# A new order of work on all engines in the second attention of a transformer block, with merged vector operations and rotation on GpSimd

## The edit

In each unit one maximum and one subtraction run over both PSUM banks, where there were two of each, one for each bank. The next unit's mask matmuls wait for that one subtraction. For tiles 3 and 4 the product by the cosines and the two additions of the rotation go from VectorE to GpSimd (`pool_rotate`). ScalarE runs a one-column exponential and a one-column Silu ahead of the first real ones, so that the loads of their tables come earlier. Six zero matmuls (fillers, `spin`) stand ahead of the transposes of tile 3, and the fillers before transposes of probabilities are placed on their own (`pe_spin_p`). The lists of all four engines are written anew; below are the additions in the functions and the cores of the lists of TensorE and VectorE. On GpSimd the order becomes normalize(0), sin and rotate of tile 3, normalize(1), lo of tile 3, split_lo(4), split_lo(5), sin and rotate of tile 4, normalize(2).

```diff
@@ -1024,6 +1024,8 @@
             dve.wait_ge(self.v_done, i - 1)
         dve.tensor_tensor(self.qkv[s][:], self.qkv_ps(i), self.bias[:], ALU.add).then_inc(self.qkv_saved, 1)
+        if i in LATE:
+            return
         dve.wait_ge(self.qkv_saved, i + 1)
         cos = self.rope[:, i, 0, :].unsqueeze(1).to_broadcast([P, heads, HD])
         dve.tensor_tensor(self.by_cos[s][:].rearrange("p (h d) -> p h d", d=HD),
@@ -1046,6 +1048,19 @@
         for m in range(2):
             ins = pool.tensor_copy(self.v[:, i, m::2, m * HD:(m + 1) * HD], v[:, m::2])
         ins.then_inc(self.v_done, 1)
+    def pool_rotate(self, i):
+        pool, s, heads = self.nc.gpsimd, i % 2, self.QK // HD
+        cos = self.rope[:, i, 0, :].unsqueeze(1).to_broadcast([P, heads, HD])
+        pool.tensor_tensor(self.by_cos[s][:].rearrange("p (h d) -> p h d", d=HD),
+                           self.qkv[s][:, 0:self.QK].rearrange("p (h d) -> p h d", d=HD), cos, ALU.mult).then_inc(self.cos_done, 1)
+        pool.wait_ge(self.cos_done, i + 1)
+        pool.wait_ge(self.sin_done, i + 1)
+        pool.wait_ge(self.lo_done, i)
+        pool.tensor_tensor(self.q[:, i, :], self.by_cos[s][:, 0:D], self.by_sin[s][:, 0:D], ALU.add)
+        pool.tensor_tensor(self.k_rot[:].rearrange("p h d -> p (h d)"), self.by_cos[s][:, D:self.QK], self.by_sin[s][:, D:self.QK],
+                           ALU.add).then_inc(self.rot_done, 1)
     def dve_rotate(self, i):
         dve, s = self.nc.vector, i % 2
@@ -1121,6 +1136,7 @@
         self.probsT = [where.take(f"at_probsT{s}", [P, N, P]) for s, where in enumerate((xT_b, area))]
         self.vw = area.take("at_vw", [P, OWN_TILES, CHUNKS, KV_HEADS, VPAD])
         self.neg_max, self.sums, self.r_sum = (area.take(f"at_{name}", [P, N]) for name in ("neg_max", "sums", "r_sum"))
+        self.warm = area.take("at_warm", [P, 2])
         self.yT = area.take("at_yT", [P, self.RH, CHUNKS, CHUNK])
         self.s_ps, self.pT_ps, self.yT_ps, self.wo_ps, self.qT_ps = banks
         self.hi_ready, self.lo_ready, self.qT_ready, self.qT_saved = (
@@ -1197,10 +1213,19 @@
             act.wait_ge(self.o_ready, u - 1)
         act.copy(self.probsT[u % 2][0:KEYS], self.pT_ps[0:KEYS, :].rearrange("p (n t) -> p n t", t=P)).then_inc(self.pT_saved, 1)
+    def act_first_exp(self):
+        act, eps = self.nc.scalar, self.keep["eps"]
+        act.activation(self.warm[:, 0:1], eps[:, 0:1], ACT.Exp)
+    def act_first_silu(self):
+        act, eps = self.nc.scalar, self.keep["eps"]
+        act.activation(self.warm[:, 1:2], eps[:, 0:1], ACT.Silu)
     def act_exps(self, u):
         act, s = self.nc.scalar, u % self.RING
-        act.wait_ge(self.shift_ready, u * self.M + self.M)
+        act.wait_ge(self.shift_ready, u + 1)
         act.activation(self.probs[s][:], self.probs[s][:], ACT.Exp, scale=1.0 / math.sqrt(HD)).then_inc(self.e_ready, 1)
     def act_meta(self, j):
@@ -1226,22 +1251,23 @@
     def dve_max(self, u):
         dve = self.nc.vector
-        for m in range(self.M):
-            dve.wait_ge(self.s_ready, u * self.M + m + 1)
-            sc = self.s_ps[:, m, 0:CHUNKS * KEYS].rearrange("p (c k) -> p c k", k=KEYS)
-            dve.tensor_reduce(self.neg_max[:, self.blocks(m)], sc, AX.X, ALU.max, negate=True).then_inc(self.max_ready, 1)
+        dve.wait_ge(self.s_ready, (u + 1) * self.M)
+        dve.tensor_reduce(self.per_chunk(), self.scores(), AX.X, ALU.max, negate=True).then_inc(self.max_ready, 1)
+    def per_chunk(self):
+        return self.neg_max[:].rearrange("p (m c) -> p m c", m=self.M)
+    def scores(self):
+        return self.s_ps[:, :, 0:CHUNKS * KEYS].rearrange("p m (c k) -> p m c k", k=KEYS)
     def dve_subtract(self, u):
         dve, s = self.nc.vector, u % self.RING
         if u >= self.RING:
             dve.wait_ge(self.pT_ready, u - self.RING + 1)
-        for m in range(self.M):
-            dve.wait_ge(self.max_ready, u * self.M + m + 1)
-            sc = self.s_ps[:, m, 0:CHUNKS * KEYS].rearrange("p (c k) -> p c k", k=KEYS)
-            dve.tensor_tensor(self.probs[s][:, self.blocks(m), :], sc,
-                              self.neg_max[:, self.blocks(m)].unsqueeze(2).to_broadcast([P, CHUNKS, KEYS]),
-                              ALU.add).then_inc(self.shift_ready, 1)
+        dve.wait_ge(self.max_ready, u + 1)
+        dve.tensor_tensor(self.probs[s][:].rearrange("p (m c) k -> p m c k", m=self.M), self.scores(),
+                          self.per_chunk().unsqueeze(3).to_broadcast([P, self.M, CHUNKS, KEYS]), ALU.add).then_inc(self.shift_ready, 1)
     def dve_sum(self, u):
         dve, s = self.nc.vector, u % self.RING
@@ -1298,7 +1324,7 @@
         for m in range(M):
             if u >= 1:
-                pe.wait_ge(self.shift_ready, (u - 1) * M + m + 1)
+                pe.wait_ge(self.shift_ready, u)
             pe.matmul(self.s_ps[:, m, 0:CHUNKS * KEYS], self.keep["ident_bf"][:], mask, start=True, stop=False)
         pe.wait_ge(self.qT_saved, u + 1)
@@ -1311,13 +1337,18 @@
                 if c == CHUNKS - 1:
                     ins.then_inc(self.s_ready, 1)
-    def pe_transpose_p(self, u, zeros=0):
+    def pe_spin_p(self, u):
+        if u >= 1:
+            self.nc.tensor.wait_ge(self.pT_saved, u)
+        spin(self.nc.tensor, self.keep, self.pT_ps[:, 0:512], 2)
+    def pe_transpose_p(self, u):
         pe, s = self.nc.tensor, u % self.RING
         if u >= 1:
             pe.wait_ge(self.pT_saved, u)
-        spin(pe, self.keep, self.pT_ps[:, 0:512], zeros)
         pe.wait_ge(self.p_ready, u + 1)
         for n in range(self.N):
             ins = pe.transpose(self.pT_ps[0:KEYS, n * P:(n + 1) * P], self.probs[s][:, n, :], self.keep["ident"][:])
...
@@ -1770,38 +1792,45 @@
                 at.dve_subtract(0)
                 e1.dve_add_unit(END - 1)
                 proj.dve_normalize(LATE_A)
-                at.dve_max(1)
-                at.dve_subtract(1)
                 dve.wait_ge(f.x_added, END)
                 proj.dve_statistics(2, LATE[1:2])
                 at.dve_sum(0)
+                at.dve_max(1)
+                proj.dve_cos(LATE_A)
+                at.dve_subtract(1)
                 proj.dve_normalize(LATE_B)
-                proj.dve_cos(LATE_A)
-                for u in range(NU):
-                    if u in (3, 5):
-                        at.dve_save_yT(u // 2 - 1)
-                    if u + 2 < NU:
-                        at.dve_max(u + 2)
-                        at.dve_subtract(u + 2)
-                    if u == 0:
-                        proj.dve_rotate(LATE_A)
-                    if u == 1:
-                        proj.dve_cos(LATE_B)
-                    if u + 1 < NU:
-                        at.dve_sum(u + 1)
-                    if u == 1:
-                        proj.dve_rotate(LATE_B)
-                    if u in (4, 5):
-                        at.dve_residual(u - 4)
-                        dve.wait_ge(at.x_added, u - 3)
-                        x2.dve_statistics(u - 4)
-                    if u == 5:
-                        x2.dve_normalize(0)
-                        x2.dve_normalize(1)
+                at.dve_sum(1)
+                at.dve_max(2)
+                at.dve_subtract(2)
+                proj.dve_cos(LATE_B)
+                at.dve_max(3)
+                at.dve_subtract(3)
+                at.dve_sum(2)
+                at.dve_max(4)
+                at.dve_save_yT(0)
+                at.dve_subtract(4)
+                at.dve_sum(3)
+                at.dve_max(5)
+                at.dve_residual(0)
+                at.dve_subtract(5)
+                at.dve_sum(4)
+                at.dve_max(6)
+                dve.wait_ge(at.x_added, 1)
+                x2.dve_statistics(0)
+                at.dve_subtract(6)
+                at.dve_sum(5)
+                at.dve_max(7)
+                at.dve_save_yT(1)
+                at.dve_subtract(7)
+                at.dve_sum(6)
+                at.dve_residual(1)
+                dve.wait_ge(at.x_added, 2)
+                x2.dve_statistics(1)
                 at.dve_save_yT(2)
+                x2.dve_normalize(0)
+                x2.dve_normalize(1)
+                at.dve_sum(7)
                 x2.dve_lo(0)
-                at.dve_residual(2)
-                at.dve_save_yT(3)
                 for b in range(2):
                     for s in range(S):
...
@@ -1947,54 +1978,69 @@
                 pe.wait_ge(f.silu_done, END)
                 pe.wait_ge(at.meta_ready, at.U)
                 at.pe_scores(0)
+                at.pe_transpose_q(2)
                 for u in range(END - 2, END):
                     e1.pe_down(u)
-                at.pe_transpose_q(2)
-                at.pe_scores(1)
+                spin(pe, keep, pT[:, 0:512], 6)
                 proj.pe_transpose_x(LATE_A)
                 at.pe_transpose_q(3)
+                at.pe_scores(1)
                 pe.wait_ge(f.x_added, END)
                 proj.pe_project(LATE_A)
-                for u in range(NU):
```

(167 more changed lines are left out.)

42 lines of the change are left out of this document (removed).

## The computation

```python
x = x + attn_a(layernorm(x))     # grouped attention, 32 tokens a group
x = x + ffn(layernorm(x))        # 8 experts, all computed, weighted by a router
x = x + attn_b(layernorm(x))     # the second attention, where the change acts
x = x + ffn(layernorm(x))        # the same weights again

# attn_b: D = 256, 16 query heads of 16, 4 key/value heads, window 64, 16 meta tokens
q = rope(x @ Wq + bq);  k, v = split(x @ Wkv + bkv);  k = rope(k)
scores = q @ k.T / 4             # where causal & (in window | meta), else -inf
y = softmax(scores) @ v
out = y @ Wo + bo

# ffn: for each expert e
out += w[e] * ((silu(x @ Wg[e]) * (x @ Wu[e])) @ Wd[e])
```

## The kernel as it stood

| what | value |
|---|---|
| time, median of 3 (lowest to highest) | 282.98 us (282.44 to 283.51) |
| the profiled execution's own time | 280.64 us |
| its span, slowest core | 278.8 us |
| spans of the eight cores | 271.9 to 278.8 us |
| TensorE (PE) busy over the span | 256.9 us (92%) |
| VectorE (DVE) busy | 184.8 us (66%) |
| ScalarE (ACT) busy | 116.4 us (42%) |
| GpSimd (POOL) busy | 78.9 us (28%) |

### Its profile

The page is one execution under the profiler, slowest core; times in us unless marked ns, Lnnn a source line. Parts: engine busy times, 40 slices in busy tenths (PEclk is TensorE's granted clock), DMA queues, the critical chain, the costliest instruction groups (busy, mean ns, idle before and its releaser), DMA issues. The chain is left out here.

```text
span 278.8 us, 7245 instructions; the slowest of 8 cores (271.9 to 278.8 us)
## 1 busy us (share of the span) xinstructions
PE 256.9 (92%) x2858; PEld 221.3 (79%) x2858; DVE 184.8 (66%) x477; ACT 116.4 (42%) x277; POOL 78.9 (28%) x119
## 2 busy tenths in 40 slices
PE   8999888979999999999998697988889999999993
PEld 3565656869999999999996456766779999999993
DVE  3536556686786677876658959678378667755653
ACT  3235440623445633433465437454523343333330
POOL 0504654251545700104442456455201000000000
PEclk9999997999999999999999959899999999999999
DMA  6892632051000020000030000100000000000001
GB/s 165 241 344 91 128 113 81 2 151 61 0 4 0 4 84 2 0 4 1 0 78 0 0 2 20 40 2 0 2 1 2 1 2 0 21 19 2 1 0 41
DMA packets 8730, 11.93 MB, mean 43 GB/s; under 512 B 1446, under 2 KB 4823, under 8 KB 8696
## 3 DMA queue, kind: packets, MB, share of 16 engines
q1 hardware_dynamic: 7932, 11.24, 13.9%
q10 hardware_dynamic: 764, 0.23, 0.6%
HBM read 10.00 MB, written 0.52 MB: 38 GB/s over the span
## 5 line engine op out<-in xcount | busy, mean ns | idle before, releaser
L837 ACT CAST f_mid_hi<-f_mid 128x256 fp32r<-128x256 f32 (+1 forms) x64 | 27.1, 423 | 65.2 <-DVE f_mid L847 61.3
L847 DVE TENSOR_TENSOR f_mid<-f_up,f_silu 128x256 f32<-128x256 f32 (+1 forms) x64 | 28.4, 444 | 28.1 <-ACT f_silu L829 21.2
L775 PE MATMUL f_out<-w_hi,f_mid_hi 128*128 128x256 f32 x144 | 41.3, 287 | 4.5 <-DVE f_mid_lo L853 4.2
L867 DVE SCALAR_TENSOR_TENSOR x<-f_out,w_fin,x 128x256 f32<-128x256 f32 x72 | 34.0, 481 | 15.4 <-PE f_out L775 13.0
L731 POOL TENSOR_TENSOR w_lo<-stage,w_hi 128x512 fp32r<-128x512 f32 x24 | 32.3, 1368 | 31.7 <-ACT w_hi L726 31.7
L775 PE MATMUL f_out<-w_lo,f_mid_hi 128*128 128x256 f32 x144 | 40.5, 281 | 0.0
L775 PE MATMUL f_out<-w_hi,f_mid_lo 128*128 128x256 f32 x144 | 40.4, 280 | 0.0
L829 ACT ACTIVATE f_silu<-f_gate 128x256 f32<-128x256 f32 (+1 forms) x64 | 25.6, 400 | 28.4 <-PE f_gate L775 28.2
L775 PEld LDWEIGHTS f_out<-w_hi,f_mid_hi 128*128 128x128 f32 x144 | 27.0, 188 | 6.1 <-issue 4.0
L853 DVE TENSOR_TENSOR f_mid_lo<-f_mid,f_mid_hi 128x256 fp32r<-128x256 f32 (+1 forms) x64 | 28.6, 446 | 1.6 <-ACT f_mid_hi L837 0.5
L775 PEld LDWEIGHTS f_out<-w_hi,f_mid_lo 128*128 128x128 f32 x144 | 27.1, 188 | 0.0
(11 more groups left out here) (189 smaller groups left out, 606.7 us busy)
## 6 DMA issues: line engine op xcount, KB each, us to landing
stage<-in_pieces SPq DMA_DIRECT2D x24, 256.0 KB, 6.8
aa_wa<-in_wa SPq DMA_DIRECT2D x1, 768.0 KB, 9.0
out<-x SPq DMA_DIRECT2D x4, 128.0 KB, 1.7
x<-in_x SPq DMA_DIRECT2D x1, 384.0 KB, 4.7
lowA<-in_lowA SPq DMA_DIRECT2D x1, 384.0 KB, 11.4
lowB<-in_lowB SPq DMA_DIRECT2D x1, 384.0 KB, 13.9
pb_w<-in_wb SPq DMA_DIRECT2D x1, 384.0 KB, 3.8
at_vw<-pb_v SPq DMA_DIRECT2D x4, 96.0 KB, 2.4
```

What stands on the lines that cost most here:

```text
L775: ins = pe.matmul(out_ap, a, b, start=(n == 1), stop=(n == 3 * len(pairs)))
L837: act.copy(f.mid_hi[s % MIDS][:, cols], f.mid[s % 2][:, cols]).then_inc(f.hi_done, 1)
L847: dve.tensor_tensor(f.mid[s % 2][:, cols], f.up_ps[s % 2][:, cols], f.silu[s % 2][:, cols], ALU.mult).then_inc(f.mid_done, 1)
L867: ins = dve.scalar_tensor_tensor(xs, f.out_ps[half][:, k, :], w, xs, ALU.mult, ALU.add)
```

## On the chip

The kernel now needs 2.8% less time.

The changed kernel takes 275.44 us (median of 5, lowest 272.91) against 282.44 us (median of 5) for the kernel before in the same comparison. The ratio is 0.972, with a 95% interval of 0.967 to 0.977. The prediction was 278.5 us.

The account below looks back on a forecast made before the run. It took VectorE's list and the lower clock to bound the attention stretch. VectorE 2, loads 0.5, order 1 and clock 2 gave 5.5 us, so 277.5; one back for collisions made 278.5 us, range 274.3 to 283.3.

Parts of the forecast that it names:

- The clock: Across cores: fillers and the denser order spare half of the 6.9 us between cores 7 and 4; 2 us taken.
- The term for the fillers: Six fillers on TensorE cost up to 2.6 us (441 ns each), partly in a wait, 1 us on the path.
- VectorE's list bounds this stretch: Second attention, 158 to 164 us: VectorE's list and the lower clock bound; over 4 us leave VectorE, 2 on the path.
- The work of the merge: VectorE in the second attention: merged maxima and subtractions save at most 2.5 us together for 8 units.
- The end moves one for one with the gate matmuls: Behind the second attention: the feed-forward keeps TensorE busy, so the end shifts exactly with the start of its gate matmuls.
- The table loads, 0.5 us: ScalarE: the table load of 1.3 us goes into an earlier wait, counted as 0.5 us gained.
- The new order, 1 us: Engine lists in the second attention: a ready unit can pass a late tile, 1 us more, an estimate.
- The way to the other side, 285.5 us: Second attention: slow GpSimd rotation delays late tiles, TensorE waits, clock falls, fillers only cost; 285.5 us; chance of slower 0.14.
- collisions: Whole kernel: one us taken back from the summed gain, moving 277.5 to 278.5 us.

## Looking back

### Why the prediction was right on the time, and where it was wrong

The direction was right and the time near, but partly by luck: the step that was said to set the pace failed, and most of the gain at the full clock came through the term that was a guess without a row.

**The main cause.** The kernel became faster because the new order of work in the lists of the engines lets TensorE wait less in the second attention, 4.0 us instead of 8.3 at the full clock. With the local changes alone (merged maximum and subtraction, rotation on GpSimd, table loads ahead) in the old lists the kernel took 284.5 us, 1.1% more than before; with the new lists and six fillers it takes 275.4. From the first maximum of the second attention to the end that is 126.7 against 120.6 us on cores at the full clock, 6.1 us, and the kernel before needs 125.1. The fillers have no part in this: without them the 120.6 us stay. Where within the lists the gain comes from was shown in part only. In the old lists, pulling one split of queries ahead of the rotation on GpSimd, with ScalarE's half of it, gave back 1.1 us. In the new lists the place of two score blocks was worth 0.1 us. The other places were not tried, nor the new lists without any of the local changes.

**The clock is the second cause.** The prediction gave it 2 us net, half of the 6.9 us between the slowest and the fastest core, less 1 us for the fillers and some caution. The idea was right: before, the clock fell on 2 of 8 cores within the attention, and one lost 4.6 us by it; after, on none, nor on any of 32 more in four variants that kept the fillers and all but one part of the change. Without the six fillers it fell on 4 of 8 and cost these 1.4 to 2.9 us. Old lists with the six fillers were not run. But the 6.9 us also held differences from earlier stages, and only 4.6 us were lost in the attention; without them the slowest span would have been 277.4 us (another core) instead of 278.8. The term for the fillers was wrong in both parts: they took 1.5 us, not 2.6, since six zero matmuls that follow one another start 0.25 us apart while the row's 441 ns is the length of one; and all of it lay in a wait of 2.56 us, so the path paid nothing. In the time, 7.0 us less in the medians and 4.5 us less at the full clock leave 2.5 us for the clock and the other differences between cores (3.6 us with 274.4 us, the median of the four executions in the ratio); no run measured that share by itself.

**"VectorE's list bounds this stretch": this step failed.** The prediction read it from a busy share of 5.71 of 6 us and put 2 us of the work taken from VectorE on the path. Measured in the changed kernel: the rotation put back on VectorE costs 0.6 us, the halves put back at most 0.1 us. Of the 5.71 us of busy time, 0.9 was itself a wait for GpSimd (last section), and what ended TensorE's waits there and next to it was to a good part GpSimd (4.0 of the 8.3 us, from its splits of the queries and its scaling of the probabilities). The move to GpSimd loaded the engine that TensorE waited for. The work of the merge was mis-sized too: the prediction allowed up to 2.5 us by doubling the 615 ns of a half, but a pair of halves takes 1.16 us against 1.09, and its busy time fell by 0.9 us through the merge.

**"The end moves one for one with the gate matmuls": this missed.** The first gate matmul came 2.55 us earlier and the end 4.5. TensorE waits behind that matmul too (2.3 us for VectorE before, 1.3 after), and the load for Silu moved the end by 1.15 us with the gate matmul in its place.

**The table loads, 0.5 us, were mis-sized.** Their measured worth in the new lists is 1.15 us, all from the load for Silu, since there the first Silu stands ahead of the copy of the logits that TensorE needs. In the old lists the copy stood first, and the load ahead gained nothing behind the gate matmul (81.4 us to the end before, 81.5 with it): it takes away a wait of 1.1 us that the new order brings. That for the exponential was never on the path: a load does not wait for the input of its activation, so it already ran in the wait ahead of it (the load at 149.83 us, its exponential at 152.42). The Trainium skill, in "ScalarE: Activation LUTs", section "What ACT_TABLE_LOAD costs", gives 1,283 ns for a load and about 1,380 ns more for a drain. The trace agrees on the load (1,283 ns), and shows no drain beside it: the load for Silu starts 0.02 us after the instruction ahead of it has ended, and Silu starts 1.29 us after the load.

**The new order, 1 us, was far too small.** It was the only term given as an estimate without a row. At the full clock 4.5 us less 0.6 (rotation), 0.1 (merge) and 1.15 (loads), each measured by taking it out of the changed kernel, leave 2.65 us for the order; against the same local changes in the old lists it is 6.1 us. The two numbers differ because the parts are not additive: the rotation on GpSimd gains 0.6 us in the new lists, and in the old ones it stands in front of what TensorE waits for.

**The way to the other side, 285.5 us, was named rightly in its mechanism.** It said that GpSimd is slow at the rotation, late tiles wait, and the clock falls all the same. With the old lists this was measured, though without fillers, at 284.5 us, with the clock down on 7 of 8 cores; the wait in question was the one for the split behind the rotation of tile 4, 2.56 us. In the new lists this wait is gone. The total of 278.5 us is 3.1 us too high. Too small were the order (by 1.65 us), the loads (0.65) and the clock (0.5, by the medians), and 1 us was taken back for collisions that did not come; too large was VectorE (by 1.3). That is 2.5 us, and the prediction started from 282.98 us, 0.5 above the kernel before in the comparison.

### What to carry to other kernels

Where several in-order engines feed one another, add up what the leading engine waits for and by whom each wait is ended, before moving work between the others: an engine with a higher busy share may have slack, and the one that takes the work may be the one waited for. Here VectorE was busy for 38.1 of 43.7 us before the gate matmul and 34.2 of 41.1 after, and of its 3.9 us the path got about 0.7. Moved work and the order of the lists are to be priced together; one item in front of a split that TensorE awaits cost 1.1 us, more than the 0.6 us that the move is worth. Filler matmuls belong in a known wait, where they cost nothing, and their worth is read core by core from the granted clock, since the slowest core sets the time.

### What the runs showed of the hardware

The same cosine product on VectorE took 1.39 us for tile 3 and 0.49 us for tile 4 in the kernel before (core 4; timelines of VectorE and GpSimd, start and length):

```profile
158.56 1.39 DVE L1029 TENSOR_TENSOR pb_by_cos<-pb_qkv,pb_rope 128x320 f32<-128x320 f32 x1
...
169.68 0.49 DVE L1029 TENSOR_TENSOR pb_by_cos<-pb_qkv,pb_rope 128x320 f32<-128x320 f32 x1
```

```profile
157.84 1.76 POOL L1170 TENSOR_TENSOR at_probs<-at_probs,at_r_sum 128x896 f32<-128x896 f32 x1 [0.39 <-DVE at_r_sum L1258]
...
169.72 1.17 POOL L1043 TENSOR_TENSOR pb_by_sin<-pb_qkv,pb_rope 128x320 f32<-128x320 f32 x1 [3.02 <-DVE pb_qkv L1026]
```

The first began while GpSimd scaled the probabilities and ended at 159.95 us, 0.35 us after that scaling. The second began 0.04 us ahead of GpSimd's product by the sines, and then it was GpSimd that took longer: 1.17 us, where the same product takes 0.86 us beside no such product of VectorE, as after the change. The Trainium skill says in "SBUF — State Buffer", section "Who interferes with whom", that a VectorE instruction with two inputs in SBUF contends with a GpSimd instruction that reads SBUF. It adds: "Issue order, not op shape, decides who blocks." Both pairs of rows agree. So, as a difference of the two lengths (1.39 less 0.49), the 1.9 us of the cosine products before held 0.9 us of waiting for GpSimd.

At half the granted clock (1.2 GHz) the projection of a tile went from 1.56 to 2.93 us and four transposes from 0.60 to 1.06 us. On the cores where it fell in the kernel without the six fillers it cost 1.4 to 2.9 us. On two cores with the same list and the same wait of 2.56 us it fell on one and not on the other.
